# Paired 64-row score matmuls in the second attention layer, and a mixture-of-experts router that runs batch by batch

**Trace summary.** The page is one execution under the profiler, slowest core; times in us unless marked ns, Lnnn a source line. Parts: engine busy times, 40 slices in busy tenths (PEclk is TensorE's granted clock), DMA queues, the critical chain, the costliest instruction groups (busy, mean ns, idle before and its releaser), DMA issues.

```text
span 2037.7 us, 38179 instructions
## 1 busy us (share of the span) xinstructions
PE 1818.4 (89%) x12142; PEld 1453.7 (71%) x12142; DVE 1528.2 (75%) x3685; ACT 1305.7 (64%) x3728; POOL 1213.3 (60%) x1299
## 2 busy tenths in 40 slices
PE   5999999999999999999999999999832999999980
PEld 3677777777777676667666766667532999999970
DVE  6988888888886887788778877777541777777756
ACT  3666566566666777777777777777512777777750
POOL 5545445544548886788678867776016555555555
PEclk9999999999999999999999999999955999999995
DMA  6001001001000000001000000100014666555523
GB/s 228 27 27 53 27 27 52 27 27 52 27 27 27 27 28 26 28 28 27 26 28 27 29 24 26 30 23 22 1 60 157 212 216 216 205 196 203 198 91 112
DMA packets 83273, 147.43 MB, mean 72 GB/s; under 512 B 4656, under 2 KB 60464, under 8 KB 82736
## 3 DMA queue, kind: packets, MB, share of 16 engines
q1 hardware_dynamic: 80048, 137.14, 19.8%
q0 software_dynamic: 3072, 8.39, 1.2%
HBM read 127.16 MB, written 18.35 MB: 71 GB/s over the span
## 4 chain that ended last, share of the span: by engine, by line
PE 77%; DVE 11%; issue 4%; POOL 4%; ACT 4%; DMA 0%; POOLq 0%; ACTq 0%; DVEq 0%
PE bank L796 9%; PE bank L786 8%; PE bank L811 7%; PE bank L806 6%; PE bank L782 5%; PE bank L900 4%; PE bank L901 4%; PE bank L902 4%; PE bank L748 3%; PE bank L747 3%; PE bank L749 3%; PE bank L826 3%; PE bank L827 3%; PE bank L828 3%; PE bank L914 2%
## 5 line engine op out<-in xcount | busy, mean ns | idle before, releaser
L1011 ACT ACTIVATE probs<-bank,negmax 128x128 f32<-128x128 f32 (+3 forms) x768 | 413.3, 538 | 249.4 <-DVE negmax L1198 246.0
L1210 DVE TENSOR_SCALAR probs<-probs,rinv 128x128 f32<-128x128 f32 (+3 forms) x768 | 466.0, 607 | 0.1
L1198 DVE TENSOR_REDUCE negmax<-bank 128x1 f32<-128x128 f32 (+3 forms) x768 | 364.0, 474 | 102.4 <-PE bank L788 100.9
L1022 ACT ACTIVATE probsT<-bank 128x128 f32<-128x128 f32 (+3 forms) x768 | 341.3, 445 | 152.7 <-PE bank L796 149.3
L796 PE MATMUL bank<-identity,probs 128*128 128x128 f32 x1920 | 341.7, 276 | 23.3 <-ACT probsT L1022 12.9
L796 PEld LDWEIGHTS bank<-identity,probs 128*128 128x128 f32 x1920 | 207.0, 141 | 75.1 <-issue 36.4
L613 POOL TENSOR_TENSOR times_cos<-projected,cosT 128x512 f32<-128x512 f32 x80 | 123.6, 1545 | 213.2 <-ACT projected L988 211.5
L900 PE MATMUL bank<-slot_hi,w_hi 128*128 128x256 f32 x736 | 209.1, 284 | 1.8 <-DVE slot_lo L1369 1.8
L901 PE MATMUL bank<-slot_lo,w_hi 128*128 128x256 f32 x736 | 208.9, 284 | 0.0
L902 PE MATMUL bank<-slot_hi,w_lo 128*128 128x256 f32 x736 | 208.9, 284 | 0.0
L599 POOL TENSOR_TENSOR w_lo<-w_qkv,w_hi 128x256 fp32r<-128x256 f32 x192 | 162.9, 848 | 59.4 <-ACT w_hi L956 49.2
(11 more groups left out here) (184 smaller groups left out, 5149.4 us busy)
## 6 DMA issues: line engine op xcount, KB each, us to landing
w_even<-w_in_dram SPq DMA_DIRECT2D x36, 1024.0 KB, 7.0
w_odd<-w_in_dram SPq DMA_DIRECT2D x33, 1024.0 KB, 7.0
w_qkv<-wa_in_dram SPq DMA_DIRECT2D x16, 768.0 KB, 4.4
w_qkv<-wb_in_dram SPq DMA_DIRECT2D x16, 768.0 KB, 4.4
w_o<-oa_in_dram SPq DMA_DIRECT2D x16, 512.0 KB, 3.9
w_o<-ob_in_dram SPq DMA_DIRECT2D x16, 512.0 KB, 3.8
slot_tok<-slot_rows SPq DMA_DIRECT2D x23, 256.0 KB, 9.6
slot_results<-result SPq DMA_DIRECT2D x23, 256.0 KB, 2.2
```

The lines of the kernel that those rows point to most:

```text
L1011: act.activation(probs[:, i, 0:w], score_bank[unit % N_SCORE][:, 0:w], ACT.Exp, bias=negmax[:, i:i + 1], accum_out=rowsum[:, i:i + 1]).the ...
L1022: act.activation(probsT[:, j % 2, i, 0:q + 1, q * P:(q + 1) * P], turn_bank[unit % N_TURN][:, 0:(q + 1) * P].rearrange("p (k n) -> p k n", ...
L1198: dve.tensor_reduce(negmax[:, i:i + 1], score_bank[unit % N_SCORE][:, 0:(Q_ORDER[unit % QT] + 1) * P], AX_X, ALU.max, negate=True).then_in ...
L1210: dve.tensor_scalar(probs[:, i, 0:w], probs[:, i, 0:w], rinv[:, i:i + 1], None, ALU.mult)\
```

**Old kernel.**

| what | value |
|---|---|
| median of three runs | 2042.98 us (2042.01 to 2044.53) |
| the profiled execution's own time | 2039.44 us |
| its span | 2037.7 us |
| TensorE busy | 1818.4 us, 89% of the span |
| VectorE, ScalarE, GpSimd busy | 75%, 64%, 60% |
| chain of work that ended last | TensorE 77%, VectorE 11%, issue 4%, GpSimd 4%, ScalarE 4% |

**Task.**

```python
x = x + layernorm(L0_attn(layernorm(x)))                  # 16 heads of 128, 4 key heads, rotary
h0 = layernorm(x)
# second layer: NH, NKV, D = 32, 8, 64
scores = einsum('bhqd,bhkd->bhqk', q, k) / sqrt(D)        # k, v repeated over 4 heads
attn = softmax(where(causal, scores, finfo.min))
h = h0 + (attn @ v) @ wo
t = rmsnorm(h, ln2_w)
probs = softmax(t @ gate_w)                               # 8 experts
topw, topi = top_k(probs, 2);  topw = topw / sum(topw)
y = sum over the two experts e of topw * ((relu(t @ w1[e]) * (t @ w3[e])) @ w2[e])
x = x + layernorm(h + y)
```

**Patch.** The scores of the second layer are taken for two heads at a time: each is one f32 matmul over 64 rows, one head in rows 0 to 63 of the array, the other in rows 64 to 127, into two banks. Queries and keys are no longer split; ScalarE writes the queries straight to `qT`. The order of units within a pair of heads is changed accordingly. The router runs per batch, at fixed units of the following steps, and the last batch's beside the first three expert blocks. For this each expert has room for all 2048 rows in the list (so 36 transfers clear it, three a step, where before there were fewer), the first `EARLY` (5) blocks are full blocks of the first three batches, and a block's place in the list is read from a table. The results of a block go back into the rows that it came from. The weights of the first blocks are loaded earlier, `w1`, `w3` apart from `w2`. Two score banks are asked for at once out of three.

```diff
+EARLY = -(-(TOPK * (T - S) - E * (SLOTS - 1)) // SLOTS)
+PEELED = 3
+def query_tile(unit):
+    step, u = place_of(unit)
+    return Q_ORDER[u % QT] if layer(step) == 0 else Q_ORDER[u // 2 % QT]
+ROUTE = (*spread("route_stats", 0, (15, 16, 18, 19)), ("route_gather", 0, 20), ("route_scale", 1, 5),
+         *spread("route_rows", 1, (6, 7, 8, 9)), ("route_turn", 1, 10, 0), ("route_turn", 1, 12, 1),
+         ("logits", 1, 17), ("route_logits", 1, 18), ("route_exp", 1, 19), *spread("route_top", 1, (20, 21, 22, 24)),
+         ("ranks", 1, 26), *spread("route_slots", 1, (27, 28, 29)), ("scatter", 2, 4, 0), ("scatter", 3, 4, 1))
+ROUTE_LATE = (*spread("route_rows", 0, (1, 1, 2, 2)), ("route_turn", 0, 4, 0), ("route_turn", 0, 5, 1),
+              ("logits", 0, 7), ("route_logits", 1, 0), ("route_exp", 1, 1), *spread("route_top", 1, (2, 3, 4, 5)),
+              ("ranks", 1, 6), *spread("route_slots", 1, (7, 8, 9)), ("scatter", 2, 2, 0), ("scatter", 2, 4, 1),
+              *spread("table_late", 2, (2, 3, 4, 5)))
+BEGIN = (("turn_block", 9), ("take_block", 9), ("w13_high", 10, 0), ("w13_high", 10, 1), ("w13_high", 11, 2),
+         ("w13_high", 12, 3), ("block_low", 10), ("w13_low", 10, 0), ("w13_low", 12, 1), ("w13_low", 12, 2),
+         ("w13_low", 16, 3))
...
+            for j in range(2):
+                load_w13(expert_of(j), j)
...
+            for j in range(2):
+                load_block(rows_of(j), j)
+            sp.wait_ge(y_psum_ready, 2 * STEPS)
+            for j in range(2):
+                load_w2(expert_of(j), j)
...
+            def scatter(b, half):
+                if b == 0 and half == 0:
+                    pool.wait_ge(rows_cleared, 16 * len(CLEARS))
+                pool.wait_ge(slots_ready, TOPK * (b + 1))
+                for tile in range(2 * half, 2 * half + 2):
+                    for n in range(TOPK):
+                        i = b * QT + tile
+                        pool.indirect_dma_start(out=slot_rows, out_offset=bass.IndirectOffsetOnAxis(
+                            ap=slot_of[n][:, i:i + 1], axis=0), in_=rtok[:, tile, :], in_offset=None)\
+                            .then_inc(scattered[b], 16)
+                pool.wait_ge(scattered[b], 16 * TOPK * 2 * (half + 1))
...
-                else:
-                    kv, wide = h // 4, max(w, 2 * P)
-                    for n, part in enumerate(keys_of(step)):
-                        pe.matmul(dst[:, 0:wide], q_hl[h // 2][:, h % 2, q * P:w], part[:, kv, 0:wide],
-                                  start=(n == 0), stop=False)
...
+            def pair_scores(unit):
...
+                pe.wait_ge(probs_ready, unit + 2)
+                for i in range(2):
+                    rows = slice(i * D2, (i + 1) * D2)
+                    pe.matmul(score_bank[(unit + i) % N_SCORE][:, 0:w], qT[rows, j, q * P:w],
+                              k_both[rows, step % 2, j // 2, 0:w], start=True, stop=False)
+                for i in range(2):
+                    pe.matmul(score_bank[(unit + i) % N_SCORE][:, q * P:w], identity_b[:, :], causal_b[:, :],
+                              start=False, stop=True).then_inc(scores_ready, 1)
...
+                elif n < ALL_UNITS and n % 2 == 0:
+                    pair_scores(n)
```

More of the change, by code:

```diff
@@ L34 @@
 SA = SLOTS // P
+EARLY = -(-(TOPK * (T - S) - E * (SLOTS - 1)) // SLOTS)
+PEELED = 3
+SPARE_BLOCKS = BLOCKS - TOPK * T // SLOTS
+SLOT_ROWS = E * T + SPARE_BLOCKS * SLOTS
+CLEAR_WIDTH = KT * S
+CLEARS = range(0, SLOT_ROWS // P * H, CLEAR_WIDTH)
+CLEARS_PER_STEP = 3
 LN_EPS = 1e-5
@@ L52 @@
 POOL_LOW = (1, 4, 6)
+W2_FIRST = ((), (0, 1), (2, 3), (4, 5, 6, 7))
 DVE_LOW = tuple(f for f in range(FT) if f not in POOL_LOW)
@@ L192 @@
 X_NUMBER = in_order(("project", "output"), [("project", t, 0) for t in FIRST_TILES])
-O_NUMBER = in_order(("values", "turn_v", "rows"), FIRST_ROWS)
+O_NUMBER = in_order(("values", "turn_v", "rows", "route_turn", "logits", "ranks"), FIRST_ROWS)
 ROWS_NUMBER = in_order(("rows",), FIRST_ROWS)
@@ L251, in program @@
         block_start = sb("block_start", [P, BLOCKS, E])
+        htok = sb("htok", [P, QT, H])
+        rtok = sb("rtok", [P, QT, H])
+        router_T = sb("router_T", [P, KT, S])
+        inv_r = sb("inv_r", [P, TILES])
+        expert_base = sb("expert_base", [P, QT, E])
+        e_max = sb("e_max", [P, QT])
+        e_sum = sb("e_sum", [P, QT])
+        e_prob = sb("e_prob", [P, QT, E])
+        e_top = sb("e_top", [P, QT, E])
+        e_topi = sb("e_topi", [P, QT, E], U32)
+        e_topf = sb("e_topf", [P, QT, E])
+        pick = sb("pick", [P, QT, E])
+        choice = [sb(f"choice{n}", [P, QT, E]) for n in range(TOPK)]
+        share = [sb(f"share{n}", [P, TILES]) for n in range(TOPK)]
+        chosen_b = sb("chosen_b", [P, QT * E], BF16)
+        run = sb("run", [P, TILES + 1, E])
+        whole_i = sb("whole_i", [P, E], I32)
+        sums = [sb(f"sums{n}", [P, E // 2 + E]) for n in range(4)]
+        used = sb("used", [P, E + 1])
+        place = sb("place", [P, QT, E])
+        slot_f = sb("slot_f", [P, QT])
+        slot_of = [sb(f"slot_of{n}", [P, TILES], U32) for n in range(TOPK)]
+        passed = sb("passed", [P, BLOCKS, E])
+        block_expert_f = sb("block_expert_f", [P, BLOCKS])
+        block_expert = sb("block_expert", [P, BLOCKS], I32)
+        hole = sb("hole", [P, E])
+        skipped = sb("skipped", [P, BLOCKS, E])
+        block_row_f = sb("block_row_f", [P, BLOCKS])
+        block_row = sb("block_row", [P, BLOCKS], I32)
         both, turning, second, experts = ExitStack(), ExitStack(), ExitStack(), ExitStack()
@@ L283, in program @@
         turning.close()
[L284 to L293, removed]
+        k_both = sb("k_both", [P, 2, 2, S], stack=second)
         second.close()
@@ L311, in program @@
         rows_all = sb("rows_all", [P, TILES, H], stack=experts)
[L312 to L333, removed]
         experts.close()
-        hT_rows = hT[:, :, :].rearrange("p k (i h) -> p (k i) h", h=H)
+        second_rows = w13[0][:, :, :, :].rearrange("p n k (a h) -> p (n k a) h", h=H)
         x_loaded = [sem(f"x{b}_loaded") for b in range(B)]
@@ L398, in program @@
         slots_ready = sem("slots_ready")
-        scattered = sem("scattered")
-        weights_loaded = [sem("weights_even_loaded"), sem("weights_odd_loaded")]
+        rows_known = sem("rows_known")
+        scattered = [sem(f"scattered{b}") for b in range(B)]
+        w13_loaded = [sem("w13_even_loaded"), sem("w13_odd_loaded")]
+        w2_loaded = [sem("w2_even_loaded"), sem("w2_odd_loaded")]
         block_loaded = [sem("block_even_loaded"), sem("block_odd_loaded")]
@@ L487, in _ @@
                     load_wo(step - 2)
+                    clear_rows(CLEARS[CLEARS_PER_STEP * (step - 3):CLEARS_PER_STEP * (step - 2)])
             sp.wait_ge(wo_ready, QTILES * (STEPS - 1))
             load_wo(STEPS - 1)
[L491 to L502, removed]
+            def expert_of(j):
+                return sp.value_load(block_expert[0:1, bass.ds(j, 1)], min_val=0, max_val=E - 1)
+            def load_w13(e, par):
+                for n, src in enumerate((w1_in, w3_in)):
+                    sp.dma_start(w13[par][:, n, :, :], src[bass.ds(e * H, H), :].rearrange("(k p) n -> p k n", p=P))\
+                        .then_inc(w13_loaded[par], 16)
@@ new lines, in load_w2, with rows_of, load_block @@
+            def load_w2(e, par):
+                sp.dma_start(w2[par][:, :, :], w2_in[bass.ds(e * F, F), :].rearrange("(k p) n -> p k n", p=P))\
+                    .then_inc(w2_loaded[par], 16)
+            def rows_of(j):
+                row = sp.value_load(block_row[0:1, bass.ds(j, 1)], min_val=0, max_val=SLOT_ROWS - SLOTS)
+                return bass.ds(row, SLOTS)
+            def load_block(rows, par):
+                sp.dma_start(slot_tok[:, par, :, :], slot_rows[rows, :].rearrange("(a p) h -> p a h", p=P))\
+                    .then_inc(block_loaded[par], 16)
@@ L503, in store_result @@
+            def store_result(j, rows, par):
                 sp.wait_ge(result_ready, RESULT0 + j + 1)
-                sp.dma_start(slot_results[bass.ds(j * SLOTS, SLOTS), :].rearrange("(a p) h -> p a h", p=P),
+                sp.dma_start(slot_rows[rows, :].rearrange("(a p) h -> p a h", p=P),
                              result[:, par, :, :]).then_inc(result_stored[par], 16)
-            for n in range(X_ALL - N_X, X_ALL):
-                sp.wait_ge(*emptied(n))
             sp.wait_ge(experts_ready, 1)
-            load_expert(0, 0)
@@ L511, in _ @@
[L511 to L514, removed]
+            sp.wait_ge(proj_psum_ready, PROJ * STEPS)
+            for j in range(2):
+                load_w13(expert_of(j), j)
+            sp.wait_ge(rows_known, 1)
+            for b in range(B - 1):
+                sp.wait_ge(scattered[b], 16 * TOPK * QT)
+            sp.wait_ge(o_psum_ready, OPSUM0 + QTILES * STEPS)
+            for j in range(2):
+                load_block(rows_of(j), j)
@@ L518, in next_block @@
```

(239 more changed lines are left out.)

422 lines of the change are left out of this document (187 added, 235 removed).

**After the run.** Slower: a run takes 0.53% more time than it did.

| what | before | after |
|---|---|---|
| median of six runs | 2042.49 us | 2050.88 us |
| ratio, with its 95% interval | | 1.0053 (1.0043 to 1.0063) |
| the profiled execution's own time, its span | 2039.44, 2037.7 us | 2051.59, 2049.8 us |
| first layer | 655.7 us | 655.4 us |
| second layer | 805.9 us | 886.1 us |

The first layer's last such activation starts at 655.7 us before and 655.4 us after, the last of all at 1461.6 and 1541.5 us. The span grew by 12.1 us: the second layer cost 80.2 us more, the stretch behind it 87.4 us less, and the expert blocks 19.7 us more; the first layer and the tail stayed within 0.3 us.

A forecast was written before the change was run, and what follows sets the result against it. The prediction took TensorE to bound the second layer's attention, and summed 2043 - 65 (stretch behind the attention) - 40 (scores) + 40 (router's work and waits) = 1978 us; range 1930 to 2040 us.

The forecast's parts named there:

- TensorE is the limit in the second layer: Second layer's attention: TensorE limits, busy 382 of 400 us from 1000 to 1400 us, the other engines 290 to 310.
- The waits and the router's work take 40 us there, which the gain of the scores pays for: Second layer: router matmuls, its VectorE and GpSimd work and bank waits cost 40 us, offset by some 40 gained on scores.
- Side by side the scores save the array 40 us: Second layer's scores: a pair takes 0.60 us instead of 0.77, saving TensorE 0.17 each over 256 pairs, some 40 us.
- Routing beside the attention saves 65 us behind it: Between the last values matmul and the first expert matmul: about 101 us fall to 35, so 65 us saved.
- The strongest way to the other side is that 64-row matmuls do not run side by side: Second-layer scores: pairs cost 1.2 us each, 150 us over 256 pairs, time about 2125 us; chance under one in five.

**Why the prediction was wrong.**

The main cause of the 0.5% loss: the second layer's scores are now asked for in pairs that take two of three score banks, and the array waits for the exponentials to give a bank back. With three banks a pair (units n, n+1) needs the exponentials of unit n-2, the first head of the pair that has only just left the array. In the trace of the changed kernel TensorE waited 73.8 us for them between 700 and 1460 us, in 72 waits, where the kernel before had 11.6 us in 30. With a fourth bank and the wait one unit shorter the kernel took 2006.4 us; with the fourth bank but the old wait it took 2051.1, so that this wait is worth 45 us. With the pairs alone, and the router as before, it took 2093.8.

The forecast was 1978 us, 73 us below the 2050.9 us that were measured. Two of its terms share that: the waits and the router's work in the second layer, put at 40 us, came to 80, and the 40 us that the score pairs were to give back did not come. The stretch behind the attention gave about 3 us more than forecast.

Point by point, with each step of the forecast in a few words first:

- *TensorE is the limit in the second layer*: right of the kernel before, and the step that hid the failure. From 1000 to 1400 us it was busy 382 of 400 us, so that nearly any time that it has to wait is lost; in the changed kernel it is busy 356 of 400. The forecast weighed busy time and put a lump of 40 us for the router and the waits together.
- *The waits and the router's work take 40 us there, which the gain of the scores pays for*: this is the step that failed. The pairs by themselves lengthen the second layer by 55.4 us (861.3 against 805.9), nearly all of it idle time of TensorE, and the router moved in by another 24.8 us (886.1 against 861.3), 80.2 us where the forecast had a net of zero. The loop from a pair's scores to the release of its bank could have been summed from the trace of before: a pair's scores, a maximum (0.47 us in the mean), an exponential (0.54 and 0.21), and what stands ahead of it in ScalarE's order. In an instance of the trace after, from a pair's end to the release of its first bank, it was 2.7 us (877.5 to 880.2), 1.2 of them after the maximum was there, while ScalarE did other work, and TensorE had 1.61 us too little work to fill it. About five places of each step have such a gap: one step without routing had five waits, 5.4 us together.
- *Side by side the scores save the array 40 us*: this term failed too. The matmuls do run side by side, and yet next to nothing was saved. The time from the first matmul of a pair to its mask, in the timeline, was 0.43 us for 128 keys, 0.63 for 256, 0.85 for 384 and 1.07 for 512, 0.745 in the mean: 0.21 us for each 128 keys and a constant part of some 0.2 us. The forecast had 0.60, from eight values matmuls in one row. Their 2.38 us are about 2.1 for their columns at this slope and 0.25 besides (an estimate), so that a constant part would be paid there once in four pairs. Two heads before took 0.79 us (mean of all 512 heads, times two; the forecast had 0.77), so that the gain is 0.05 us a pair, 13 us over 256 pairs, and not 0.17. TensorE's busy time shows not even that: in a step without routing it is equal, 48.5 us before and 48.3 after, with the same 331 matmul records, and with four banks such a step took 49.7 to 50.5 us, against 49.9 to 50.9 for the same steps before the change. The Trainium skill's page "TensorEngine Tiling (Array Packing)", section Performance Considerations, says that tiling speeds up the array but not the emptying of PSUM (the memory that the score banks lie in). Of the second half the trace agrees: the exponentials that empty a bank took 0.54 us each before and 0.53 after. The first half shows only against f32 matmuls one after the other (next point but one), not against the split matmuls that the pair replaces.
- *Routing beside the attention saves 65 us behind it*: right. The stretch of 106.1 us between the last attention step and the first expert matmul shrank to 18.7, the expert blocks grew from 408.9 to 428.6 us, and 67.7 us are left. Of the 19.7 us that the expert blocks grew by, 13.2 are idle time of TensorE; in the rest it is busy longer, with a granted clock of 0.98 in place of 1.00. It idles most where the last batch is scattered: 9.9 us busy of the 19 from 1611 to 1630 us. The forecast counted 16 scatters there and 20 us; they are eight, issued from 1608.9 to 1622.9 us, which did not upset the sum. Between 1560 and 1700 us matmuls of the experts waited 12.5 us for GpSimd's weight splits in three waits. The subtraction of two runs (2093.8 with the pairs alone, 2050.9 with the router too) gives 43 us for all of the router's part, as the traces do: 67.7 less the 24.8 that it costs in the layer.
- *The strongest way to the other side is that 64-row matmuls do not run side by side*: the time ended on that side, but not by this. In the first layer one head's scores are a single f32 matmul over all 128 rows, in both kernels. From its start to its mask it took 0.23, 0.43, 0.64 and 0.87 us for 128, 256, 384 and 512 keys. A pair of heads over 64 rows each took 0.43, 0.63, 0.85 and 1.07 us: about 0.2 us more at every width, and not double.

One step of each kernel without routing shows both halves, the equal work and the idle time (stretch, length, busy time of TensorE, weight loads, VectorE, ScalarE, GpSimd); before, after, and with four banks:
```profile
861.10:912.00 50.90, 48.46 (x331) 35.30 (x329) 41.69 (x112) 38.98 (x120) 40.84 (x44) 1.00 0.09 27
```
```profile
877.30:931.00 53.70, 48.31 (x331) 31.26 (x330) 36.19 (x120) 39.67 (x120) 16.31 (x23) 1.00 0.08 26
```
```profile
862.60:913.10 50.50, 48.78 (x331) 31.44 (x330) 36.07 (x120) 38.46 (x121) 17.25 (x23) 1.00 0.10 28
```
Two of the first layer's single score matmuls, of the kernel before, each with the mask that follows (start, us, what):
```profile
104.56 0.39 PE L782 MATMUL bank<-kT,qT 128*128 128x128 f32 x2
104.79 0.22 PE L788 MATMUL bank<-causal_b,identity_b 128*128 128x128 bf16 x1
...
107.49 1.02 PE L782 MATMUL bank<-kT,qT 128*128 128x512 f32 x2
108.36 0.22 PE L788 MATMUL bank<-causal_b,identity_b 128*128 128x128 bf16 x1
```
And the pair's matmuls of the kernel after, each with the mask that follows:
```profile
880.26 0.92 PE L860 MATMUL bank<-k_both,qT 64*128 64x384 f32 x4 [1.61 <-ACT probs L1113]
881.11 0.28 PE L863 MATMUL bank<-causal_b,identity_b 128*128 128x128 bf16 x2
...
883.85 0.49 PE L860 MATMUL bank<-k_both,qT 64*128 64x128 f32 x4
884.28 0.28 PE L863 MATMUL bank<-causal_b,identity_b 128*128 128x128 bf16 x2
...
886.33 0.70 PE L860 MATMUL bank<-k_both,qT 64*128 64x256 f32 x4
886.96 0.28 PE L863 MATMUL bank<-causal_b,identity_b 128*128 128x128 bf16 x2
...
890.93 1.13 PE L860 MATMUL bank<-k_both,qT 64*128 64x512 f32 x4
892.00 0.28 PE L863 MATMUL bank<-causal_b,identity_b 128*128 128x128 bf16 x2
```
GpSimd's busy time in such a step fell from 40.8 to 16.3 us, and no run shows that this was worth anything, as forecast: GpSimd is not among what TensorE's matmuls waited for between 700 and 1460 us in the kernel before. What stays open is whether the pairs with four banks would beat the old scores if the remaining waits, 25.7 us between 700 and 1460 us for the turned probabilities, were taken away too; that was not tried. Nor was an earlier place of the exponentials in ScalarE's order with three banks. By the subtraction above, the router's part without the pairs would take about 2042 - 43 = 1999 us (an estimate; no such kernel was run), so that the pairs, even with the fourth bank (2006.4 us), are not shown to be worth anything.

**What to carry to other kernels.**

When work is issued in pairs, count the buffers again: three banks give a unit two units of lead, but a pair only one head's, and the loop from result to release (maximum, exponential, and what stands ahead of them in their engines' order) must fit into the other work that the array has between two pairs. Sum that loop from the trace's durations instead of putting a lump for "waits". A rate taken from a long row of matmuls does not hold for two at a time: here 0.60 us a pair for values matmuls in a row, 0.745 for a pair of scores alone.

**What the runs showed of the hardware.**

Two f32 matmuls over 64 rows each, in the two halves of the array and into two banks, ran together: 0.21 us more for each 128 columns, for the pair of them, as for one f32 matmul over all 128 rows (0.23 us for 128 columns, 0.87 for 512), but with a constant part of about 0.2 us that the single matmul did not have. The Trainium skill's page "TensorEngine Tiling (Array Packing)", section Key Properties, says that different tiles can run in parallel, and the trace agrees by this slope. The same section says that a change of tiling mode drains TensorE; whether the constant part comes from that, no run here shows.
